# A state-space mixer: VectorE makes the next state ahead of the next slot's decayed C

**Trace summary.** The page is one execution under the profiler, slowest core; times in us unless marked ns, Lnnn a source line. Parts: engine busy times, 40 slices in busy tenths (PEclk is TensorE's granted clock), DMA queues, the critical chain, the costliest instruction groups (busy, mean ns, idle before and its releaser), DMA issues. The chain is left out here.

```text
span 1588.6 us, 29547 instructions
## 1 busy us (share of the span) xinstructions
PE 1446.8 (91%) x8726; PEld 1047.2 (66%) x8726; DVE 1292.9 (81%) x2776; ACT 1183.9 (75%) x2900; POOL 543.6 (34%) x641
## 2 busy tenths in 40 slices
PE   6765899999999999999999999999999993489998
PEld 2554667777777777777777777777777772144443
DVE  7433688898988988888988888989889886788885
ACT  2444988788888888788787787887887871388886
POOL 6320223333333333333333333333333331254442
PEclk6887999999999999999999999999999997799999
DMA  4136653334344443434433344343433435300000
GB/s 139 40 95 236 200 164 122 123 119 122 119 128 126 126 116 125 123 118 131 116 124 124 119 123 125 116 127 113 134 117 125 121 103 187 138 14 21 20 20 34
DMA packets 101557, 182.44 MB, mean 115 GB/s; under 512 B 16304, under 2 KB 25776, under 8 KB 99696
## 3 DMA queue, kind: packets, MB, share of 16 engines
q1 hardware_dynamic: 100128, 176.47, 35.4%
q0 software_dynamic: 1280, 4.20, 0.9%
HBM read 164.76 MB, written 15.86 MB: 114 GB/s over the span
## 5 line engine op out<-in xcount | busy, mean ns | idle before, releaser
L768 PE MATMUL p_proj<-x_hi,wi_hi 128*128 128x512 f32 x768 | 239.8, 434 | 25.8 <-DVE wi_lo L959 13.1
L881 ACT ACTIVATE m_t<-cum_row,cum_col 128x128 f32<-128x128 f32 x768 | 244.3, 391 | 15.5 <-DMA cum_row<-cum_scratch 8.1
L1143 POOL TENSOR_TENSOR g_lo<-gate,g_hi 128x256 fp32r<-128x256 f32 x192 | 147.6, 769 | 223.7 <-issue 109.7
L1050 DVE SCALAR_TENSOR_TENSOR conv<-p_proj,half,conv 128x511 f32<-128x511 f32 (+2 forms) x288 | 214.9, 746 | 7.9 <-ACT conv L916 1.1
L768 PE MATMUL p_proj<-x_lo,wi_hi 128*128 128x512 f32 x768 | 211.5, 397 | 0.0
L768 PE MATMUL p_proj<-x_hi,wi_lo 128*128 128x512 f32 x768 | 211.0, 396 | 0.0
L768 PEld LDWEIGHTS p_proj<-x_hi,wi_hi 128*128 128x128 f32 x768 | 139.5, 191 | 66.0 <-DVE conv L1054 19.2
L1094 DVE TENSOR_TENSOR c_dec<-e_row,c_t 128x512 f32<-128x512 f32 x192 | 132.4, 689 | 60.6 <-DMA e_row<-ecum_scratch 59.9
L1159 POOL TENSOR_TENSOR h_dec<-h_next,e_row 128x256 f32<-128x256 f32 x96 | 84.1, 876 | 275.1 <-DVE h_next L1101 275.1
L1138 POOL TENSOR_TENSOR y_acc<-y_acc,sq 128x256 f32<-128x256 f32 x178 | 130.9, 735 | 115.2 <-ACT sq L906 108.0
L768 PEld LDWEIGHTS p_proj<-x_lo,wi_hi 128*128 128x128 f32 x768 | 145.3, 189 | 35.2
(11 more groups left out here) (194 smaller groups left out, 2897.9 us busy)
## 6 DMA issues: line engine op xcount, KB each, us to landing
cum_row<-cum_scratch SPq DMA_DIRECT2D x192, 256.0 KB, 3.3
e_row<-ecum_scratch SPq DMA_DIRECT2D x192, 256.0 KB, 3.6
stage<-in_w_in SPq DMA_DIRECT2D x48, 256.0 KB, 3.7
acc<-in_w_ffn SPq DMA_DIRECT2D x12, 1024.0 KB, 8.0
stage<-in_w_ffn SPq DMA_DIRECT2D x48, 256.0 KB, 4.1
stage<-in_w_out SPq DMA_DIRECT2D x24, 256.0 KB, 3.9
tern_scratch<-piece SPq DMA_DIRECT2D x48, 128.0 KB, 1.8
tern<-tern_scratch SPq DMA_DIRECT2D x12, 512.0 KB, 6.7
```

The lines of the kernel that those rows point to most:

```text
L768: last = pe.matmul(out, w[c], x[c], start=(p == 0 and c == 0 and not begun), stop=(p == len(passes) - 1 and c == len(w) - 1 and not more))
L881: ins = act.activation(m_t[:, (s + 1) % 2, h, :], cum_row[:, h, :], ACT.Relu, scale=-1.0, bias=cum_col[:, at, h:h + 1])
L1050: dve.scalar_tensor_tensor(out=cv[:, back:], in0=p_proj[j % 2][:, 0:SEQ - back], scalar=half[:, 6 * j + tap:6 * j + tap + 1], in1=cv[:, ba ...
L1143: pool.tensor_tensor(g_lo[:, (s - 1) % 2, :, :], gate[:, :, :], g_hi[:, (s - 1) % 2, :, :], ALU.subtract).then_inc(glo_done, 1)
```

**Old kernel.**

| | before |
|---|---|
| time, median of 3 runs | 1592.38 us |
| the profiled execution's own time | 1590.37 us |
| its span | 1588.6 us |
| PE busy | 1446.8 us (91%) |
| DVE busy | 1292.9 us (81%) |
| ACT busy | 1183.9 us (75%) |
| POOL busy | 543.6 us (34%) |
| PE busy in 650 to 950 us | 298.4 of 300 us, granted clock 1.00 |
| PE busy in 130 to 250 us | 100.1 of 120 us, granted clock 0.94 |
| PE busy in 1250 to 1350 us | 72.7 of 100 us, granted clock 0.90 |
| load of `e_row`: 192 times, from issue to landing | 3.6 us (median) |

**Reference program.**

```python
def step(h, ins):
    x_t, B_t, C_t, dt_t = ins
    dA = jnp.exp(A * dt_t)[..., None, None]
    h = dA * h + B_t[..., :, None] * x_t[..., None, :]
    y_t = jnp.einsum('bhnp,bhn->bhp', h, C_t) + D_param[None, :, None] * x_t
    return (h, y_t)
_, ys = jax.lax.scan(step, h0, ...)
y = _rms(y, inner_norm_w) * jax.nn.silu(z)
return x + (y @ out_proj_w.T) * RES_MULT
```

**Modification.** In a slot's VectorE program, the addition that makes `h_next` (three slots of four) moves from behind `c_dec` of the next slot to ahead of it. As `h_dec`, which follows `h_next`, no longer comes after `c_dec` by itself, the load of the next row waits for `c_dec` in every slot, beside `h_dec` where there is one.

```diff
             def load_e(g, s):
                 of = d["ecum"][s % SLOTS, bass.ds((g + s // SLOTS) * (GH * P), GH * P)].partition_broadcast(P)
                 if (s - 1) % CHUNKS < CHUNKS - 1:
                     wait(sp, hdec_done, 12, g, state_count((s - 1) // CHUNKS, (s - 1) % CHUNKS))
-                else:
-                    wait(sp, cdec_done, 16, g, s)
+                wait(sp, cdec_done, 16, g, s)
                 sp.dma_start(e_row[:, :, :].rearrange("p h c -> p (h c)"), of).then_inc(e_in, 16)
...
+                if exists(g, s):
+                    if q < CHUNKS - 1:
+                        wait(dve, s_done, 12, g, state_count(i, q))
+                        wait(dve, hdec_done, 12, g, state_count(i, q))
+                        dve.tensor_tensor(h_next[:, :, :], h_dec[:, :, :],
+                                          p_s[:, 0:GC].rearrange("p (h c) -> p h c", h=GH), ALU.add
+                                          ).then_inc(h_done, 1)
                 if s >= -1 and exists(g, s + 1):
                     at = slice(((s + 1) % SLOTS) * P, ((s + 1) % SLOTS + 1) * P)
                     wait(dve, e_in, 16, g, s + 2, 16)
...
                     dve.tensor_tensor(c_dec[:, :, :], e_row[:, :, :],
                                       k["c_t"][:, at].unsqueeze(1).to_broadcast([P, GH, P]), ALU.mult
                                       ).then_inc(cdec_done, 1)
-                if exists(g, s):
-                    if q < CHUNKS - 1:
-                        wait(dve, s_done, 12, g, state_count(i, q))
-                        wait(dve, hdec_done, 12, g, state_count(i, q))
-                        dve.tensor_tensor(h_next[:, :, :], h_dec[:, :, :],
-                                          p_s[:, 0:GC].rearrange("p (h c) -> p h c", h=GH), ALU.add
-                                          ).then_inc(h_done, 1)
```

**Effect.** About level: a run takes 0.32% more time than it did.

The kernel after takes 1599.02 us (1595.91 to 1601.52, 8 runs), the kernel before in the same comparison 1593.43 us (1591.2 to 1595.89, 8 runs). The ratio is 1.0032, 95% interval 1.0019 to 1.0045: slower by 5.6 us. The two profiled executions lie further apart than the medians, at 1601.52 and 1590.37 us, with spans of 1599.7 and 1588.6 us, so the traces show the difference about twice as large.

The account below looks back on a forecast made before the run. The prediction took TensorE to set the pace, with 6.8 us of waits for other engines in 1050 us. It summed 1592.4 - 0.5 (steady stretch) - 2.5 (ends of the mixer) = 1589.4 us, range 1584.5 to 1593.5.

Parts of the forecast that it names:

- TensorE sets the pace where the change acts: From 250 to 1300 us TensorE's waits for other engines sum to only 6.8 us, so little can be gained there.
- With the state first, decayed C and the decayed state run side by side: In a slot, VectorE's decayed C (0.69 us) and GpSimd's decayed state (0.67 us) would overlap instead of following one another.
- No work is added: The change only reorders; freed VectorE time in the steady stretch can return only part of TensorE's 6.6 us wait.
- about 0.6 us earlier: In two slots of four the next row's load could leave about 0.6 us earlier.
- 2.5 us at the ends of the mixer: Products of decayed C start 0.41 us sooner per slot, the earlier row adds 0.6 us: about 2.5 us over three slots.
- 0.5 us: In the steady stretch, freed VectorE time returns 0.5 us of TensorE's 6.6 us wait for the convolution.
- The slower case named in the prediction: Decayed C waits for TensorE's state product; every fourth slot's later load reaches the projections: 1599 us, slower at chance 0.11.
- 3.0 us forecast: The whole predicted gain: 0.5 us in the steady stretch and 2.5 us at the ends of the mixer.

**Why the prediction was wrong.**

**The main cause.** The kernel after is 0.32% slower (1599.02 against 1593.43 us) because GpSimd's decayed state now meets VectorE's gate product and holds it up. Both read two operands from SBUF. The gate's mean went from 425 to 600 ns, 33.6 us over 192 products; the product that used to be hit, that of the tanh with the convolution, gave back 11.8 us. This late work stands in VectorE's program ahead of the convolution's taps, and TensorE's projections wait for their result: that wait rose from 11.7 to 22.6 us over the run, in traces whose spans differ by 11.1 us. With the new order kept and the decayed state made to wait until decayed C is done, the gate was back at 418 ns, the wait at 9.8 us, and the kernel took 1582.04 us against 1590.89 us for the kernel before, a ratio of 0.9941 (0.9924 to 0.9958).

**"TensorE sets the pace where the change acts": its small waits bounded neither the loss nor the gain.** TensorE waited only 6.8 us in 1050 us before the change, and the prediction took that as a bound on the gain there. It is no bound on a loss: TensorE was busy for 298.4 of 300 us in the steady part, but VectorE, close behind it, for 263. Nor did it bound the gain: in the new order with the decayed state of second and third chunks cut to one column per head, the ten middle groups took 957.4 us, not 966.4, 9.0 us less, though TensorE had stood idle for only 5.8 us in them. Its busy time there fell too, from 960.6 to 956.0 us, for the same products, so some delay must lie in what the profile counts as busy; where is not shown.

**"With the state first, decayed C and the decayed state run side by side": the step that failed.** They started so, but did not run so, and the gate behind them was left out of the sum. In one slot the decayed state began 0.21 us into decayed C (709.28 against 709.07 us) and took 0.94 us where it had taken 0.67 us, while decayed C kept its 0.68 us and the gate, next in line, took 0.84 us, not 0.41 us. The reading is that the decayed state waited for decayed C to end, ran then, and held up the gate. All 96 decayed states of second and third chunks began inside decayed C, and in 81 of them it was the gate that came next, with a mean of 0.84 us. The Trainium skill states this rule (SBUF — State Buffer, section "Who interferes with whom"): a VectorE instruction with two SBUF inputs contends with a GpSimd instruction that reads SBUF, and whichever comes second blocks until the first is done. The trace agrees with it in these lengths, and in what kept its own: 230 of the 288 taps and 35 of the 144 additions of the state, each with one operand in PSUM, ran beside GpSimd and kept their lengths, 0.75 us at most for a tap and 0.42 us for an addition.

**"No work is added": wrong in effect.** No VectorE instruction was added, but VectorE's busy time rose from 1292.9 to 1313.9 us.

**The load leaves "about 0.6 us earlier" in two slots of four: right.** From the start of the chunk's result (y) to the issue of the load it took 2.37 us in one slot before (704.34 to 706.71) and 2.03 us in the same slot after (708.22 to 710.25), only 0.34 us less. But over all slots of the two kinds the median fell from 3.05 to 2.50 us and from 2.58 to 2.04 us, about 0.55 us in each. So the earlier row came and did not save the time.

**"2.5 us at the ends of the mixer": near, and "0.5 us" between them: the mis-sized term.** TensorE idled 5.7 us before the products of decayed C in the run before and 3.4 us after, nearly all of it at the ends of the mixer. A small copy that VectorE makes early in the first group and again in the last slot of each of the first eleven groups marks the stretches. From the first copy to the second it took 83.95 us before and 83.22 us after (180.13 to 264.08, 180.90 to 264.12), and from the last copy to the last gate 92.5 and 91.1 us (1230.51 to 1323.0, 1242.27 to 1333.4): 2.1 us less together. That is read from one execution of each kernel, and one kernel's times differ by more than that between executions (1591.2 to 1595.89 us before). It was the ten groups between (264.08 to 1230.51 before, 264.12 to 1242.27 after) that lost: 966.4 to 978.2 us, 11.7 us in these two executions, where the prediction had counted a gain of 0.5 us. The new order's own gain there was mis-sized too: with the decayed state held until decayed C is done, the ten groups took 962.9 us, 3.5 us less than before.

**The slower case named in the prediction, 1599 us: the number was met by luck, not by its mechanism.** It had decayed C wait for TensorE's state product and the later load of every fourth slot reach the projections. That load left later in a quarter of its slots only: 1.23 us after y began in one before the change, 1.56 us in the same one after it, with the median over all at 1.58 and 1.59 us. VectorE's idle time at decayed C fell, from 60.6 to 54.5 us, all of it for the row, and the state's addition waited 0.4 us for TensorE's state product in the whole run.

**What the order itself is worth.** With the decayed state of the second and third chunk cut to one column per head, so that it holds up nothing of note, the new order took 1577.39 us and the old 1582.46 us: a gain of 5.1 us. VectorE's idle time at decayed C was 46.2 us in the new order and 61.3 us in the old, which fits a state's addition that now fills part of that gap and a shorter loop of the row. With the whole decayed state held until decayed C is done, the gain was 8.9 us (1582.04 against 1590.89). So the new order was worth 5 to 9 us, more than the 3.0 us forecast, and the overlap turned it into a loss.

**What to carry to other kernels.**

When an instruction moves on one engine, ask which instruction of another engine it releases sooner and what that one will then run beside; in these runs VectorE and GpSimd operations that both read all their operands from SBUF took turns (a gate of 0.41 us became one of 0.84 us), so an earlier start on GpSimd was paid by VectorE. If the move is good otherwise, let GpSimd wait until what comes next on VectorE has an operand in PSUM, as far as that can be had: here one added wait, after which that was so for 45 of the 96 decayed states, turned +0.3% into -0.6%. And a small wait of the engine that sets the pace is no bound on what can be lost, and not a safe one on what can be gained.

**What the runs showed that had not been expected.**

GpSimd's operation did not wait for a free stretch of VectorE: though VectorE's products follow back to back, the decayed state was done 0.47 us after decayed C ended, and it was the gate behind that grew (0.84 us for a 0.41 us product). The instruction that GpSimd met kept its length (decayed C, 0.69 us in the mean before and after); the delay fell on the one after it.

The overlap was already costly in the kernel before. Its tanh products had a mean of 802 ns against 682 ns with the short decayed state, 11.5 us of VectorE over 96 products, and the kernel with the short one was 8.4 us faster (1582.46 against 1590.89 us), though VectorE was busy for only 81% of the span. Holding the decayed state until decayed C is done did not remove that overlap: 30 of the 96 tanh products were still lengthened (815 ns in the mean). With the short decayed state the new order took 1577.39 us, 4.7 us less than with that wait.
